# Identity transposes in TensorE's waits, in a six-stage decoder on 8 cores

### Which function is being tuned?

```python
x = x + _L0_attn_ref(_layernorm(x), ...)         # 16 heads of 64, q and k of unit length, 2 null keys, ALiBi, causal
x = x + _L0_xattn_ref(_layernorm(x), ctx, ...)   # 8 heads of 16 over the 77 context rows
x = x + _L0_ffn_ref(_layernorm(x), ...)          # 160 experts of 64, top 8, and a shared one
x = x + _L1_attn_ref(_layernorm(x), ...)         # 16 heads of 8, causal
x = x + _L1_xattn_ref(ctx, ctx, _layernorm(x), mask, ...)   # 16 heads of 8 over the context
x = x + _L1_ffn_ref(_layernorm(x), ...)          # 8 experts of 256, top 2

def _layernorm(x, axis=-1, eps=1e-05):
    m = jnp.mean(x, axis=axis, keepdims=True)
    v = jnp.var(x, axis=axis, keepdims=True)
    return (x - m) / jnp.sqrt(v + eps)
```

### What does the change do?

TensorE is given transposes of the identity by the identity, into a PSUM bank that the kernel doesn't read before it is written again: 60 in the first attention, behind the wait for q, k and v and ahead of the first pair, and 16 in each of the five later stages, directly ahead of the wait for the layer norm. No semaphore is waited for or raised by them.

```diff
+def keep_busy(k, pe, bank, count):
+
+    for n in range(count):
+        pe.transpose(k.ps[:, bank, n % NT * P:(n % NT + 1) * P], k.ident[:], k.ident[:])
...
+                keep_busy(k, pe, RING[2], 60)
                 for g in range(2):
                     prepare_q(g)
                     prepare_k(g)
...
+                keep_busy(k, pe, Y[1], 16)
                 pe.wait_ge(k.z_ready, k.n_ln + 1)
                 for t in range(2):
                     transpose_normed(t)
...
+                keep_busy(k, pe, YB, 16)
                 pe.wait_ge(k.z_ready, k.n_ln + 1)
                 for t in range(NT):
                     last = pe.transpose(ps[:, TB, t * P:(t + 1) * P], k.z[:, t, :], k.ident[:])
...
+                keep_busy(k, pe, SB, 16)
                 pe.wait_ge(k.z_ready, k.n_ln + 1)
                 for t in range(NT):
                     last = pe.transpose(ps[:, OB, t * P:(t + 1) * P], k.z[:, t, :], k.ident[:])
...
+                keep_busy(k, pe, YB, 16)
                 pe.wait_ge(k.z_ready, k.n_ln + 1)
                 for t in range(NQ):
                     last = pe.transpose(ps[:, TB, t * P:(t + 1) * P], k.z[:, t, :], k.ident[:])
```

### What does the profiler show before the change?

How to read it: one execution, slowest core, us unless ns; L and a number is a source line. 1 busy time by engine, 2 the same in 40 slices (tenths; PEclk the granted TensorE clock), 3 DMA queues, 4 the chain that set the end, 5 groups by cost and what they waited for, 6 DMA issues and landing times. The chain is left out here.

```text
span 472.6 us, 6672 instructions; the slowest of 8 cores (464.6 to 472.6 us)
## 1 busy us (share of the span) xinstructions
PE 375.3 (79%) x2124; PEld 269.2 (57%) x2124; DVE 303.2 (64%) x673; ACT 283.3 (60%) x558; POOL 260.7 (55%) x311
## 2 busy tenths in 40 slices
PE   0396689999999847589899999998728776578796
PEld 0284576666766534466577777775415454346685
DVE  5679757777764139565755555569476876371696
ACT  3386756666665115368888888876225887343472
POOL 4688755555553043233877777769741434483063
PEclk9997789999999969779999999999966999877799
DMA  7240000000000000214332222210070000000000
GB/s 178 46 76 11 2 0 1 2 0 1 1 2 0 1 0 0 69 44 136 89 90 88 81 80 79 60 59 25 0 268 0 1 1 1 1 1 1 1 1 11
DMA packets 28518, 17.85 MB, mean 38 GB/s; under 512 B 3580, under 2 KB 27588, under 8 KB 28484
## 3 DMA queue, kind: packets, MB, share of 16 engines
q1 hardware_dynamic: 28484, 17.43, 13.1%
HBM read 17.29 MB, written 0.13 MB: 37 GB/s over the span
## 5 line engine op out<-in xcount | busy, mean ns | idle before, releaser
L1328 POOL TENSOR_TENSOR f_wl<-f_raw,f_wh 128x1024 fp32r<-128x1024 f32 (+1 forms) x25 | 53.7, 2148 | 15.4 <-ACT f_wh L1418 15.4
L1333 POOL TENSOR_TENSOR f_hl<-f_hid,f_hh 128x1024 fp32r<-128x1024 f32 x20 | 49.1, 2455 | 21.6 <-ACT f_hh L1425 21.6
L1449 ACT ACTIVATE f_act_h<-ps 128x512 f32<-128x512 f32 x80 | 47.3, 607 | 18.5 <-PE ps L250 17.8
L476 POOL TENSOR_SCALAR a_prob<-a_prob,a_rsum 128x130 f32<-128x130 f32 (+1 forms) x64 | 33.5, 544 | 41.8 <-DVE a_rsum L730 41.8
L596 ACT ACTIVATE a_prob<-a_sc,a_nmax 128x130 f32<-128x130 f32 (+1 forms) x64 | 35.8, 560 | 31.9 <-DVE a_nmax L719 31.4
L1464 DVE TENSOR_TENSOR f_hid<-f_act_h,ps 128x1024 f32<-128x1024 f32 x40 | 47.0, 1215 | 10.9 <-PE ps L1362 10.9
L1468 DVE TENSOR_TENSOR f_hl<-f_hid,f_hh 128x1024 fp32r<-128x1024 f32 x20 | 29.4, 1471 | 32.6 <-ACT f_hh L1425 32.6
L248 PE MATMUL ps<-f_xh,f_wh 128*128 128x512 f32 (+1 forms) x112 | 43.9, 392 | 2.8 <-POOL f_wl L1328 2.4
L1425 ACT ACTIVATE f_hh<-f_hid 128x1024 fp32r<-128x1024 f32 x40 | 42.7, 1067 | 5.5 <-DVE f_hid L1464 5.2
L719 DVE CUSTOM_DVE_ANT_0 a_sc<-ps,a_bias 128x130 f32<-128x130 f32 (+1 forms) x64 | 30.0, 490 | 19.9 <-PE ps L250 12.9
L249 PE MATMUL ps<-f_xh,f_wl 128*128 128x512 f32 (+1 forms) x112 | 41.2, 368 | 0.0
(11 more groups left out here) (356 smaller groups left out, 1019.4 us busy)
## 6 DMA issues: line engine op xcount, KB each, us to landing
f_raw<-in_expert_gates SPq DMA_DIRECT2D x20, 256.0 KB, 3.0
f_raw<-in_expert_downs SPq DMA_DIRECT2D x20, 256.0 KB, 3.3
f_dense<-in_dense_pairs SPq DMA_DIRECT2D x4, 768.0 KB, 6.8
a_qn<-in_L_attn_w_q SPq DMA_DIRECT2D x1, 512.0 KB, 6.1
a_kn<-in_L_attn_w_kv SPq DMA_DIRECT2D x1, 512.0 KB, 8.0
a_vv<-in_L_attn_w_kv SPq DMA_DIRECT2D x1, 512.0 KB, 8.9
a_vv<-in_L_attn_w_out SPq DMA_DIRECT2D x1, 512.0 KB, 5.5
x_resid<-in_x SPq DMA_DIRECT2D x1, 256.0 KB, 3.2
```

The costliest lines, as they stand in the source:

```text
L476: last = pool.tensor_scalar(prob[:, h % RP, i, 0:keys(i)], prob[:, h % RP, i, 0:keys(i)], rsum[:, h % RP, i:i + 1], 0.0, ALU.mult, ALU.add)
L1328: pool.tensor_tensor(wl[n % WR][:, cols, :], raw[n % WR][:, cols, :], wh[n % WR][:, cols, :].bitcast(F32), ALU.subtract).then_inc(s["low_o ...
L1333: pool.tensor_tensor(hl[u % (R // 2)][:], hid[u % (R // 2)][:], hh[u % (R // 2)][:].bitcast(F32), ALU.subtract).then_inc(s["hl_odd"], 1)
L1449: act.activation(act_h[w % RA // 2][:, w % 2, :], k.bank(HB[w % len(HB)]), ACT.Silu).then_inc(s["act_done"], 1)
```

### How long did it take before?

| | |
|---|---|
| time, median of 3 runs | 475.31 us (474.16 to 495.35) |
| profiled execution, slowest core (core 4) | span 472.6 us |
| all cores | 464.6 to 472.6 us, granted clock 0.918 to 0.939 |
| busy share of the span | PE 79%, VectorE 64%, ScalarE 60%, GpSimd 55% |
| first pair's transposes begin | 44.59 us |
| first transposes of the layer norm in stages 2 to 6 | 172.24, 199.35, 351.63, 411.05, 439.03 us |

### What did the forecast say?

TensorE waits for other engines and comes back at half clock, a part of that cost lying on the path. Before 475.3, plus 1 in the first attention, minus 5 at later layer norms: about 471.5 us, range 467 to 477.

### What happened to the run time?

Change in run time: +0.78%.

The changed kernel took 478.52 us (median; 477.76 to 479.68) beside 475.34 us for the kernel before (474.16 to 495.35): a ratio of 1.0078, 95% interval 1.0055 to 1.0100. It is slower by 0.8%.

The account below looks back on a forecast made before the run.

Parts of the forecast that it names:

- The 60 at full clock: First attention: 60 transposes take 6.6 us, to about 48.1 us; first pair 3.5 us late; net loss about 1 us.
- the score products give back 1.3 us at full clock: First attention, behind the first pair's transposes: the first six score products run at full clock and give back 1.3 us.
- 5 us gained at the later layer norms: Where the clock holds, perhaps 2 us on the path gained per stage, in two and a half of four stages: 5 us.
- stage 4, where no gain was expected: Long wait of stage 4: the 16 transposes end much earlier than the normed rows come, so no gain.
- The strongest way to the other side: Clock falls before normed rows at every layer norm; 60 partly at half clock, first pair 6 us late: 480 us.

### Why was the prediction wrong?

I forecast 471.5 us (467 to 477), a gain of 0.8%; the kernel took 478.5 us, a loss of 0.8%, outside of the range. The main cause of the loss is the 60 transposes in the first attention: they outlast the wait that they were put into. With them alone the kernel was slower by 0.36% (ratio 1.0036, 1.0019 to 1.0053), and with them taken out of the changed kernel it was level with before (0.9987, 0.9964 to 1.0010), as it was with 24 in their place, which end inside the wait (0.9995, 0.9976 to 1.0014). The 16s at the layer norms did not pay it back: with them alone the mean of the cores fell by 1.9 us, but the slowest core, which sets the time, only by 0.4.

- **The 60 at full clock, about 6.6 us, first pair 3.5 us late, net loss 1 us: the mechanism was right, the size too small.** With the 60 alone they took 6.7 us on every core and made the pair 3.3 us late on the mean of the cores. In the changed kernel's profiled execution they took 6.7 to 7.9 us, as the clock was 0.81 under a part of them on most cores, and the pair was 3.8 us late (7.3 us behind v in place of 3.5). Of these 3.8 us, 1.3 were won back by the first score and 0.9 more by the first transposes of probabilities; the stage took 1.5 us more (128.3 against 126.8), 1.4 with the 60 alone. The prediction had the score products give back 1.3 us at full clock; on the slowest core of the changed kernel, and on six of eight with the 60 alone, the clock fell to half between 51 and 54 us, behind TensorE's wait for q's low part. One reading was off, without effect on the sum: a granted clock of 0.62 from 42 to 43 us puts the end of the full clock at about 42.2 us, not 42.4. The sum 475.3 + 1 - 5 is 471.3, which was given as about 471.5.
- **5 us gained at the later layer norms, where 16 transposes ahead of the wait keep the clock full: this is the step that failed.** It assumed that the clock, once held to the normed rows, stays full through the work behind them, that such work at full clock is time off the path, and that the gain of a core is a gain of the kernel. With the 16s alone the mean of the cores fell by those 1.9 us, not 5; the time fell by 0.13%, not to be told from none.
  - Stage 2 (the first cross attention) took 25.8 us in the changed kernel and 25.9 with the 16s alone, against 27.7 before; but it took 26.7 in the kernel with the 60 alone, which has nothing new there, and 27.6 with the 60 and the cross attentions' 16s, so a large part of that is chance.
  - In the last stage the mean fell by 1.2 us (33.9 to 32.7), where 2 was assumed. The clock was full from the normed rows on for some 2.5 us and then half for some 3.4 us on seven of eight cores; before it was half for 6 to 9 us. The gain is not certain on a core: in each of five other profiled executions with these 16s, one to three cores took 34.9 to 36.3 us, more than any core before (34.2).
  - In stage 3 (the first experts), on the core read below, the clock held into the router's products and was half under the products behind them. The stage as a whole took 151.1 us against 151.3.
  - In stage 5 (the second cross attention) six of eight cores took 26.7 to 26.9 us, where before all but one took 24.3 to 24.8. On these cores a second half-clock stretch fell on the probabilities' transposes and the values, where TensorE was busy without a gap. With the cross attentions' 16s taken out, all eight cores were at 24.2 to 24.7 us, and the kernel as a whole at 1.0026 (0.9990 to 1.0063). Over the seven profiled executions with 16 transposes ahead of this stage, 23 of 56 cores had that loss, from six of eight down to none; over the three without them, one of 24 did. So the 16s make it more frequent and do not fix where it falls.
  - In stage 4, where no gain was expected, there was none (59.0 us before, 58.7 changed).
- **The sum left out the spread.** The standard deviation of the cores' spans went from 1.9 us to 2.8 with the 16s alone, as the losses above hit some cores and not others, and was 2.1 us with those of the cross attentions taken out of the changed kernel. A lower mean with a wider spread gave nearly the same maximum of eight.
- **The strongest way to the other side** (the clock falls before the normed rows come, the 60 partly at half clock, 480 us) named the right direction for the wrong reason: none of the 60 ran at half clock, and the transposes of the normed rows in stages 3, 5 and 6 ran at full clock on all cores.

How stage 3 looked, on core 4 of the changed kernel, timeline of PE:

```profile
195.18 1.94 PE L256 MATMUL ps<-ident 128*128 128x128 f32 x16 [1.22 <-PEq L106]
198.98 0.66 PE L1387 MATMUL ps<-ident,ln_out 128*128 128x128 f32 x4 [1.87 <-DVE ln_out L286]
...
201.51 0.28 PE L248 MATMUL ps<-f_rwh,f_xh 128*128 128x160 f32 x1
...
202.42 0.42 PE L249 MATMUL ps<-f_rwh,f_xl 128*128 128x160 f32 x1
```

and its windows:

```profile
201.00:202.00 1.00, 0.86 (x8) 0.89 (x8) 0.00 (x0) 0.57 (x1) 1.00 (x1) 1.00 0.00 0
202.00:203.00 1.00, 1.00 (x8) 1.00 (x7) 0.00 (x0) 0.00 (x0) 0.03 (x1) 0.57 0.00 0
203.00:204.00 1.00, 1.00 (x4) 0.59 (x3) 0.89 (x2) 0.00 (x0) 0.00 (x0) 0.50 0.41 125
```

The clock fell at about 202.1 us, with TensorE busy again since 201.14, behind waits of 1.87 and 1.50 us: here the fall came when the work was already under way. The Trainium skill, "TensorE: Matmul & The Clock Gate", Part 1 ("The HAM clock gate"), says that the look at TensorE's activity is free-running and so the point of a change varies with where the work falls in it. The traces fit that and do not prove it: with the same code, stage 5 of the changed kernel took 24.1 us on one core and 26.8 on another.

What stays open: whether the whole of the first measurement's 0.8% is in the change (two later executions give 0.27%, the sum of the parts 0.23%). In the one of its four executions that was profiled, all eight cores ran at a clock of 0.81 for 9 to 15 us in the first stage, which no profiled execution of the parts or of before shows; it lengthened the 60 by 0.5 us on the mean of the cores, and whether the other three had it is not known. Open too is what decides on which cores the clock falls inside a cross attention.

### What carries over to other kernels?

Filler that keeps TensorE's clock up must end before the awaited data arrives on every core: count it against the shortest wait, not against the mean one, and at the slowest pace that the traces show for it (here 0.11 us a transpose at full clock, 0.13 on the cores at 0.81). Even then it won nothing in the first attention, where VectorE sets the pace right behind the wait (24 transposes, 0.9995), and in stage 5 the clock could fall in the next wait, ahead of work that matters more. On several cores, judge such a change by the slowest core and the spread and not by the mean granted clock, which rose here from 0.92 to 0.95 while the kernel got slower.

### What did the runs show of the hardware?

- A full clock is not kept by work that ended shortly before. With 24 transposes in place of the 60, TensorE worked for most of 41.2 to 47.2 us and then stood still; on the slowest core the clock fell at about 48.4 us, 1.2 us later. It was still at 0.50 at 53 to 56 us, although TensorE had been busy since 49.1, but for 0.1 us.
- A third level stands in the traces beside full and half: 0.81. It is no average of the two, as windows of 0.5 us within this one read 0.81 each. A window of the changed kernel's slowest core, in the projections of q, k and v and so ahead of the change:

```profile
36.00:39.00 3.00, 3.00 (x13) 2.51 (x12) 2.36 (x3) 2.71 (x4) 2.57 (x4) 0.81 0.11 18
```

and one of another execution of the changed kernel, in the first attention, where each of the windows from 80 to 180 us read 0.81:

```profile
100.00:120.00 20.00, 20.00 (x118) 15.16 (x118) 13.24 (x41) 12.30 (x33) 10.44 (x23) 0.81 0.00 1
```

  From layer norm to layer norm the first attention took 172.6 us there on the mean of the cores, and 157.4 in the execution shown first. The Trainium skill, "TensorE: Matmul & The Clock Gate", Part 1, tells of a peak-current limit at 13/16 of the clock once three cores of a die run dense matmuls; 0.81 agrees with that level. No run here shows what sets it off.
